# A two-layer graph kernel: one adjacency transpose moved, support halves, bias work and weight load reordered

## What was changed

- The DMA of half 0 of adjacency tile 1 is issued after the four transposes of the last block's pieces; before, it stood ahead of them.
- The load of W1 goes from among the x loads to behind the first adjacency loads; its split (ScalarE's high half, VectorE's low half), its transposes and GpSimd's scaling of it follow later.
- GpSimd adds the bias to blocks 0 to 3 first, and then does the scaling of W1 and the two reductions for the node softmax; before, the reductions and the scaling came first and block 3 followed `rsqrt(0)`.
- ScalarE writes support's high half of group 4 before it waits for block 0's row maximum, and group 5's before the high half of the first piece.
- VectorE computes block 0's row maximum before its last check of the adjacency, and W1's low half after that check.
- The Newton steps of the last two rows go from three operations on two columns to two operations for each column.

```diff
--- before.py
+++ after.py
@@ -287,8 +287,6 @@
             load_group(3)
             transpose_group(1)
             load_group(4)
-            sp.dma_start(w1_sb.rearrange("p (o d) -> p o d", d=D), w1.rearrange("(o p) d -> p o d", p=P)
-                         ).then_inc(w_loaded, 16)
             transpose_group(2)
             load_group(5)
             transpose_group(3)
@@ -300,15 +298,17 @@
             transpose_group(7)
             for h in range(2):
                 sp.dma_start(A[:, h, :], adj_halves[0, h]).then_inc(a_loaded[h], 16)
-            for s in range(2):
-                sp.wait_ge(w1_split, s + 1)
-                sp.dma_start_transpose(w16[:, s, :, :, :].rearrange("p o k n -> p (o k) n"), w1_halves[s]
-                                       ).then_inc(wt_loaded, 16)
+            sp.dma_start(w1_sb.rearrange("p (o d) -> p o d", d=D), w1.rearrange("(o p) d -> p o d", p=P)
+                         ).then_inc(w_loaded, 16)
             for b, (dest, source) in enumerate(((b0_sb, b0), (b1_sb, b1))):
                 sp.dma_start(dest[:, :], bass.AP(source.tensor, source.offset, [[0, P], [1, D]])
                              ).then_inc(b_loaded[b], 16)
             for h in range(2):
                 refill_adj(0, h, adj_halves[1, h])
+            for s in range(2):
+                sp.wait_ge(w1_split, s + 1)
+                sp.dma_start_transpose(w16[:, s, :, :, :].rearrange("p o k n -> p (o k) n"), w1_halves[s]
+                                       ).then_inc(wt_loaded, 16)
 
             def transpose_piece(i, b, w, first=False):
                 sp.wait_ge(p_split, W * i + w + 1)
@@ -353,9 +353,9 @@
             sp.wait_ge(u_stored, 16 * (NB // 2 - 1))
             load_transposed(0, pair_rows(0))
             store_pair(NB - 1, pair_rows(NB // 2 - 1))
-            load_transposed_half(1, 0, at_half)
             for w in range(W):
                 transpose_piece(NB - 1, 1, w)
+            load_transposed_half(1, 0, at_half)
             load_transposed_half(1, 1, at_loaded[1])
             sp.wait_ge(u_stored, 16 * (NB // 2))
             for w in range(W):
@@ -612,22 +612,22 @@
 
             pool.wait_ge(consts, 6)
 
-            pool.wait_ge(node_dve, 1)
-            nc.gpsimd.partition_all_reduce(small[:, 1:2], small[:, 0:1], P, RMAX).then_inc(node_pool, 1)
-            pool.wait_ge(node_act, 1)
-            nc.gpsimd.partition_all_reduce(small[:, 4:5], small[:, 3:4], P, RADD).then_inc(node_pool, 1)
-            pool.wait_ge(wt_loaded, 32)
-            nc.gpsimd.tensor_scalar(w16[:, 2, :, :, :].rearrange("p o k n -> p (o k n)"),
-                                    w16[:, 0, :, :, :].rearrange("p o k n -> p (o k n)"), 1.0 / HM_SCALE, None,
-                                    ALU.mult).then_inc(w1_scaled, 1)
             pool.wait_ge(b_loaded[0], 16)
             pool.wait_ge(b_loaded[1], 16)
             pool.wait_ge(x_split, NG)
             add_bias(0)
             add_bias(1)
             add_bias(2)
+            add_bias(3)
+            pool.wait_ge(wt_loaded, 32)
+            nc.gpsimd.tensor_scalar(w16[:, 2, :, :, :].rearrange("p o k n -> p (o k n)"),
+                                    w16[:, 0, :, :, :].rearrange("p o k n -> p (o k n)"), 1.0 / HM_SCALE, None,
+                                    ALU.mult).then_inc(w1_scaled, 1)
+            pool.wait_ge(node_dve, 1)
+            nc.gpsimd.partition_all_reduce(small[:, 1:2], small[:, 0:1], P, RMAX).then_inc(node_pool, 1)
+            pool.wait_ge(node_act, 1)
+            nc.gpsimd.partition_all_reduce(small[:, 4:5], small[:, 3:4], P, RADD).then_inc(node_pool, 1)
             rsqrt(0, 0, first=True)
-            add_bias(3)
             rsqrt(1, 1, first=True)
             with pool.Fori(2, NB - 3, 2) as i0:
                 for b in range(2):
@@ -749,8 +749,6 @@
                 high_support(g)
                 high_x(g + 3)
             high_x(7)
-            act.wait_ge(w_loaded, 64)
-            nc.scalar.activation(w1_halves[0], w1_sb, ACT.Copy, scale=W1_SCALE).then_inc(w1_split, 1)
             high_h(4)
             high_h(5)
             high_h(6)
@@ -763,20 +761,22 @@
             act.wait_ge(a_loaded[1], 16)
             negate(0, 2, first=True)
             negate(0, 3, first=True)
-            for h in range(2):
-                to_bytes(0, 0, h, first=True)
+            to_bytes(0, 0, 0, first=True)
+            act.wait_ge(w_loaded, 64)
+            nc.scalar.activation(w1_halves[0], w1_sb, ACT.Copy, scale=W1_SCALE).then_inc(w1_split, 1)
+            to_bytes(0, 0, 1, first=True)
             act.wait_ge(consts, 6)
             for l in range(2):
                 nc.scalar.activation(diagonal[:, l, :], ident[:, :], ACT.Copy, scale=BYTE_ONE * 256.0 ** l
                                      ).then_inc(diagonal_ready, 1)
 
+            high_support(4)
             act.wait_ge(negmax_ready, 1)
             exps(0, 0, 0)
-            high_support(4)
             exps(0, 0, 1)
+            high_support(5)
             act.wait_ge(w1_split, 2)
             high_part(0, 0, 0, first=True)
-            high_support(5)
             high_support(6)
             exps(0, 0, 2)
             high_support(7)
@@ -932,10 +932,6 @@
                 low_support(g)
                 low_x(g + 3)
             low_x(7)
-            dve.wait_ge(w1_split, 1)
-            nc.vector.scalar_tensor_tensor(out=w1_halves[1], in0=w1_sb, scalar=W1_SCALE, in1=w1_halves[0],
-                                           op0=ALU.mult, op1=ALU.subtract, accum_out=w1_guard[:, :]
-                                           ).then_inc(w1_split, 1)
             for g in range(NG // 2, NG):
                 low_h(g)
 
@@ -1070,8 +1066,14 @@
 
             for w in range(W):
                 mask_and_max(0, 0, w, first=True)
+                if w == W - 1:
+                    row_max(0, 0)
                 check(0, w, first=True)
-            row_max(0, 0)
+                if w == W - 1:
+                    dve.wait_ge(w1_split, 1)
+                    nc.vector.scalar_tensor_tensor(out=w1_halves[1], in0=w1_sb, scalar=W1_SCALE, in1=w1_halves[0],
+                                                   op0=ALU.mult, op1=ALU.subtract, accum_out=w1_guard[:, :]
+                                                   ).then_inc(w1_split, 1)
             dve.wait_ge(diagonal_ready, 2)
             low_support(4)
             low_support(5)
@@ -1271,10 +1273,14 @@
             link(nc.vector.tensor_scalar(ny[:, :].bitcast(I32), nv[:, :].bitcast(I32), -0.5, float(RSQRT_SEED), ALU.mult,
                                          ALU.add))
             for _ in range(RSQRT_STEPS):
-                link(nc.vector.tensor_tensor(nt[:, :], ny[:, :], ny[:, :], ALU.mult))
-                link(nc.vector.tensor_tensor(nt[:, :], nt[:, :], nvh[:, :], ALU.mult))
-                link(nc.vector.scalar_tensor_tensor(out=ny[:, :], in0=nt[:, :], scalar=1.5, in1=ny[:, :],
-                                                    op0=ALU.add, op1=ALU.mult))
+                for b in range(2):
+                    mark(nc.vector.scalar_tensor_tensor(out=nt[:, b:b + 1], in0=ny[:, b:b + 1], scalar=nvh[:, b:b + 1],
+                                                        in1=ny[:, b:b + 1], op0=ALU.mult, op1=ALU.mult))
+                join()
+                for b in range(2):
+                    mark(nc.vector.scalar_tensor_tensor(out=ny[:, b:b + 1], in0=nt[:, b:b + 1], scalar=1.5,
+                                                        in1=ny[:, b:b + 1], op0=ALU.add, op1=ALU.mult))
+                join()
             for b, total in enumerate((y, y2)):
                 dve.wait_ge(stored[b], 8 * (NB - 2))
                 nc.vector.tensor_scalar(obuf[:, b, :], total[:, :], meanvar[:, b, 0:1], ny[:, b:b + 1],
```

## The computation

```python
def layer0(x, adj, weight, bias, node_w, edge_w):
    node_att = softmax(x @ node_w, axis=0)
    h = x @ edge_w
    e = where(adj > 0, h @ h.T, -9e15)
    edge_att = softmax(e, axis=1)
    return adj * (node_att * edge_att) @ (x @ weight) + bias

def layer1(H, adj, W, b):
    A = adj + eye(N)
    d = sum(A, axis=0) ** -0.5
    return tanh((d[:, None] * A * d[None, :] @ H) @ W.T + b)

x = layernorm(x + layer0(x, adj, L0_gnn_weight, L0_gnn_bias, L0_gnn_node_w, L0_gnn_edge_w))
x = layernorm(x + layer1(x, adj, L1_gnn_W, L1_gnn_b))
```

## Where the time went without the edit

| what | value |
|---|---|
| time, median of 3 (lowest to highest) | 985.37 us (984.44 to 985.86) |
| the profiled execution: its own time; its span | 984.99 us; 983.2 us |
| TensorE busy (matmul) | 954.8 us, 97% |
| VectorE busy | 745.1 us, 76% |
| ScalarE busy | 612.1 us, 62% |
| GpSimd busy | 176.0 us, 18% |
| share of TensorE in the chain that ended last | 84% |
| mean granted TensorE clock | 0.995 |
| issue to landing, median: transpose of a piece (from `M`; from `X`) | 4.5 us; 4.4 us |
| issue to landing, least and most: half of adjacency tile 1 (2 transfers) | 7.2 us; 7.4 us |

### Its profile

The page is one execution under the profiler, slowest core; times in us unless marked ns, Lnnn a source line. Parts: engine busy times, 40 slices in busy tenths (PEclk is TensorE's granted clock), DMA queues, the critical chain, the costliest instruction groups (busy, mean ns, idle before and its releaser), DMA issues.

```text
span 983.2 us, 17035 instructions
## 1 busy us (share of the span) xinstructions
PE 954.8 (97%) x5248; PEld 510.8 (52%) x5248; DVE 745.1 (76%) x1878; ACT 612.1 (62%) x762; POOL 176.0 (18%) x495
## 2 busy tenths in 40 slices
PE   5999999999999999999999999999989999999995
PEld 3554555555555555555555555555544544444474
DVE  4689889898888989789898898988973444455476
ACT  5578888788788887887887878878842000000010
POOL 1002142131431213223132221323120000000000
PEclk9999999999999999999999999999999999999998
DMA  9959999899988999889998899988891344423401
GB/s 237 237 137 245 199 269 237 203 244 208 255 234 197 243 204 256 235 199 242 207 247 227 217 241 206 241 221 243 181 205 24 76 105 99 89 54 87 102 23 35
DMA packets 372067, 182.13 MB, mean 185 GB/s; under 512 B 352576, under 2 KB 361792, under 8 KB 361792
## 3 DMA queue, kind: packets, MB, share of 16 engines
q1 hardware_dynamic: 372032, 181.70, 76.4%
HBM read 72.35 MB, written 20.97 MB: 95 GB/s over the span
## 4 chain that ended last, share of the span: by engine, by line
PE 84%; DVE 3%; SPq 2%; DMA 1%; issue 1%; ACT 0%; DVEq 0%
PE s_E L447 30%; PE s_O L460 20%; PE s_E L505 19%; PE s_O L462 10%; PE s_E L497 2%; PE s_E L548 2%; DMA s_PT<-s_M 1%; SPq L319 1%; SPq L344 1%; SPq L348 0%; DMA s_PT<-s_X 0%; DVE s_junk L894 0%; DVE s_M L963 0%; DVE s_nt L1023 0%; DVE s_colsum L976 0%
## 5 line engine op out<-in xcount | busy, mean ns | idle before, releaser
L447 PE MATMUL s_E<-s_hT,s_hI 128*128 128x512 f16 x1536 | 337.1, 379 | 3.2 <-DVE s_piecemax L951 2.1
L460 PE MATMUL s_O<-s_sup,s_PT 128*128 128x512 f16 x1024 | 336.2, 380 | 3.1 <-DMA s_PT<-s_X 3.1
L462 PE MATMUL s_O<-s_sup,s_PT 128*128 128x256 f16 x1024 | 279.9, 273 | 0.0
L447 PEld LDWEIGHTS s_E<-s_hT,s_hI 128*128 128x128 f16 x1536 | 149.9, 98 | 181.9 <-issue 2.9
L505 PE MATMUL s_E<-s_M,s_hT 128*128 128x512 fp8e4 x896 | 197.5, 379 | 0.0
L702 ACT ACTIVATE s_M<-s_M,s_negmax 128x1024 f32<-128x1024 f32 x128 | 145.5, 1137 | 51.7 <-DVE s_negmax L958 51.7
L460 PEld LDWEIGHTS s_O<-s_sup,s_PT 128*128 128x128 f16 x1024 | 100.5, 98 | 124.9 <-issue 5.0
L894 DVE SCALAR_TENSOR_TENSOR s_junk<-s_A 128x1024 f16<-128x1024 f32 x128 | 159.5, 1246 | 0.0
L951 DVE CUSTOM_DVE_ANT_0 s_M<-s_E,s_negs 128x1024 f32<-128x1024 f32 x128 | 156.4, 1222 | 0.3 <-issue 0.3
L712 ACT ACTIVATE s_M<-s_M 128x1024 f16<-128x1024 f32 x96 | 101.5, 1057 | 65.4 <-DVE s_M L963 58.0
L505 PEld LDWEIGHTS s_E<-s_M,s_hT 128*128 128x128 f16 x896 | 87.7, 98 | 100.5
(11 more groups left out here) (129 smaller groups left out, 700.2 us busy)
## 6 DMA issues: line engine op xcount, KB each, us to landing
s_A<-in_adj_dram SPq DMA_DIRECT2D x64, 1024.0 KB, 5.2
adj<-s_U SPq DMA_DIRECT2D x16, 1024.0 KB, 5.0
s_x<-in_x_dram SPq DMA_DIRECT2D x8, 512.0 KB, 4.6
out_dram<-s_A SPq DMA_DIRECT2D x32, 128.0 KB, 1.7
s_PT<-s_M SPq DMA_TRANSPOSE x96, 4.5
s_PT<-s_X SPq DMA_TRANSPOSE x32, 4.4
s_M<-adj SPq DMA_TRANSPOSE x17, 7.1
s_PT<-in_L_gnn_edge_w_dram SPq DMA_DIRECT2D x1, 256.0 KB, 4.1
```

The source lines that it names most:

```text
L447: last = nc.tensor.matmul(E[w % NE][:, half * CH:(half + 1) * CH], hI[:, b, s, k, :], hT[:, m, k, col:col + CH], start=(n == 0), stop=(n = ...
L460: nc.tensor.matmul(O[b][:, :], PT[:, w, t * P:(t + 1) * P], sup[:, j, :], start=(j == 0), stop=False)
L462: last = nc.tensor.matmul(O[b][:, 0:D], PT[:, w, PC + t * P:PC + (t + 1) * P], sup[:, j, 0:D], start=False, stop=(j == NB - 1))
```

## Timing with the edit

Run time went down by 0.53%.

The kernel after takes 979.63 us in the median (979.29 to 981.49, 6 executions) against 985.01 us (984.44 to 985.86, 6 executions): a ratio of 0.9947, 95% interval 0.9937 to 0.9957, 5.4 us faster. The profiled execution's span went from 983.2 to 977.5 us.

The account below looks back on a forecast made before the run. TensorE, busy for 97% of the span, was taken to bound the kernel, so only its waits at layer 1's two ends could change. 3.3 us at the end plus 2.0 at the start gave 5.3 us, so 980.1 us, range 978.0 to 982.3.

Parts of the forecast that it names:

- TensorE's waits decide: Whole kernel: TensorE, busy for 97% of the span, bounds it; only its few waits at layer 1's ends can change.
- End of layer 1: Last product of layer 1: piece out 2.9 us earlier, slow matmuls 1.9 us, new wait 1.5 us; net gain 3.3 us.
- Start of layer 1: Waits of 1.10 us (support's split) and 1.34 us (mask) go, part given back at block 0's masks; net 2.0 of 2.4 us.
- The wait at 98 us and its cause: TensorE's 1.34 us mask wait ends a stretch of saturated VectorE, whose check takes 1.63 us, not 1.22, during GpSimd's bias.
- That the bias work would cost something at block 0's masks: Contention moves to block 0's masks at 52 to 58 us, with about 0.2 us to spare per piece; part given back.
- That support's high halves ahead of the exponentials take away the 1.10 us wait at 67 us: Scores of block 1: their 1.10 us wait for the support's split goes with support ahead of the exponentials.
- The Newton steps of the last two rows as 0: End of the kernel: the changed Newton steps are worth 0.
- The strongest way to the other side: Pause of 3 us or more before layer 2 costs 5 us, block 0's masks stretch 2.5 us; 987.5 us; slower: chance 0.02.

Follow-up runs that it names:

- The kernel with the longer pause: The kernel after with only the half of adjacency tile 1 put back ahead of the four transposed pieces; 984.07 us, ratio 0.9985.

## Looking back

### Why the prediction was right in its size, and which of its steps were not

The kernel became 5.4 us faster (985.01 to 979.63 us). The main cause is the place of one DMA transfer at the end of layer 1: with the half of adjacency tile 1 behind the last four transposed pieces and nothing else changed, the kernel took 982.37 us against 985.24 us beside it, 2.9 us, and from the last block's scores to layer 2 the trace went from 36.92 to 33.77 us. The second cause is when GpSimd adds the bias and scales W1: with only its old order put back, the changed kernel took 981.40 us, 1.8 us more, 1.5 us of it from block 2's scores to the last block's.

**TensorE's waits decide: right.** It is busy for 97% of either span with the same matmuls, and the stretches that became shorter are those with its waits and its slow clock.

**End of layer 1, forecast 3.3 us: right in mechanism and in sum, with each term somewhat too large.** It said that the piece would go out 2.9 us earlier, which takes away nearly all of the wait. The wait ahead of the last product fell from 3.12 to 0.52 us, 2.6 us. It added 1.9 us for slow matmuls behind the pause; measured 1.7 us: the granted clock was 0.55 for 3.8 us behind the pause of 3.12 us and stayed at 1.00 behind that of 0.52 us. It took off 1.5 us for a new wait for the half itself. The profile counts 0.81 us of idle time there, and layer 2 started 1.0 us later than it could have: its first matmul at 723.87 us, the last one of the product at 722.78, and two matmuls in a row there start 0.11 us apart. The sum is 2.6 + 1.7 - 1.0 = 3.3 us, so the errors of the terms cancel. The profile names a VectorE instruction for the new wait, but with the half split in two quarters, each with its own semaphore, the wait was gone and the kernel took 978.53 us: TensorE had waited for the landing. The half landed 6.7 us behind its issue, where the forecast took 7.2 to 7.4 us, which had been measured in its old place.

**Start of layer 1, forecast 2.0 us out of 2.4: right in sum, in part by luck.** Up to block 2's scores the change gave 0.58 us and from there to the last block's 1.52 us, together 2.1 us. But the wait for the support's split gave about half of what was counted for it, and the loss taken off for block 0's masks did not come; the two misses offset each other.

**The wait at 98 us and its cause, GpSimd beside VectorE: right.** With GpSimd at work from 86.40 to 92.27 us, four of VectorE's instructions took 1.63 to 1.78 us instead of 1.22, and TensorE then waited 1.34 us for a mask. In the kernel after none of this is there; with the old GpSimd order put back all of it is (1.35 us). One reading was off: the check of 1.63 us at 86.67 us, which the prediction laid to the bias, ran beside GpSimd's scaling of W1 (86.40 to 88.13 us), and the bias began at 88.21 us. From block 2's scores to the last block's the change gave 1.52 us.

**That the bias work would cost something at block 0's masks: wrong.** The masks took 1.22 us under it, as without it. Only a check beside it was slowed, from 1.22 to 1.76 us, and the row maximum came no later for it: the last mask started 10.70 us behind block 0's first scores, and 10.71 us in the kernel before. A mask reads one operand from PSUM and one from SBUF; a check, VectorE's test of the adjacency's values, reads two from SBUF. The Trainium skill, GPSIMD Engine Reference, section 1 Specifications, says that GpSimd's SBUF interfaces are shared with VectorE, with contention for VectorE instructions that have two SBUF inputs. The trace agrees on both sides: 1.76 us for the check, 1.22 us for the mask.

**That support's high halves ahead of the exponentials take away the 1.10 us wait at 67 us: wrong step.** The wait fell to 0.54 us only, and with ScalarE's old order put back it was 0.56 us, at the same place (21.72 against 21.71 us behind block 0's scores). So something else brought block 1's scores forward: block 0's row maximum, which ScalarE's exponentials wait for, was computed 11.97 us behind the start of its scores and not 13.00 us, because VectorE now does it ahead of its last check. The W1 split also moved out of the stage before it; no run had one of the two without the other, but block 0's masks start at the same distance from its scores in both kernels, which leaves the lead to the row maximum. Of 1.04 us gained at block 1's first piece 0.46 us was given back at its last, where the wait for a mask grew from 0.77 to 1.24 us: the mask stands in VectorE's order behind a full queue and the reduction for the node softmax, so TensorE merely waited later. 0.58 us was left.

**The Newton steps of the last two rows as 0: nearly.** From the seed to the scaling of the last two rows VectorE took 977.54 to 979.51 us before and 971.68 to 973.83 after, 0.18 us more: six pairs of short instructions replaced nine single ones.

**Not forecast: 0.38 us of the trace's difference before block 0's scores.** TensorE's first 12 matmuls took 4.38 us before and 4.12 after, and began at 10.47 and 10.33 us. That is ahead of the first changed instruction, the W1 load, which SyncE issued at 15.16 us in the kernel before. In the profiled executions of the three programs with the old W1 load the 12 matmuls took 4.38 to 5.20 us, in the five with the late one 4.05 to 4.66, and from the first support matmul to block 0's scores it was 30.01 to 30.08 and 30.04 to 30.16 us. So the late W1 load shows no gain there, and this part is chance as far as these runs tell. The slow ones among the 12 took 0.63 us, as the matmuls did at the lower clock at the end of layer 1. The Trainium skill, TensorE: Matmul & The Clock Gate, Part 1, says that the slow matmuls at a kernel's start are "run-variable". The trace agrees: 4.05 to 4.66 us in five programs that start alike.

The strongest way to the other side, a pause of 3 us or more ahead of layer 2 that slows the clock again, did not come: the profile shows 0.81 us of idle time there, and the granted clock stayed at 1.00.

### What to carry to other kernels

Where one engine issues all DMA transfers in order, put those that the bound engine needs first at the front, even if the next stage then waits: 4.85 us of issue ahead of a needed piece cost 2.6 us of wait and 1.7 us of clock, and the later transfer cost only 1.0 us, which splitting the transfer took away in part (0.6 us in the trace). Place GpSimd's elementwise work beside VectorE instructions that read one operand from PSUM (1.22 us here, with it and without it), not beside those with two SBUF inputs (1.63 to 1.78 us). A wait taken from the bound engine counts only when the next wait on it does not take it back: 1.04 us was won at one wait here, and 0.46 us of it lost at the next.

### What the runs showed of the hardware that was not expected

- The clock's price is not fixed: behind a pause of 3.12 us 1.7 us were lost, behind one of 3.40 us 2.8 us, with the lower clock granted for 3.8 and 5.5 us. The kernel with the longer pause also spread most in time (981.78 to 984.85 us over 10 executions, the kernel with the half alone 981.76 to 982.97 over 8), and its mean granted clock was 0.996 in the fastest execution and 0.993 to 0.995 in the nine others. That the spread comes from the clock is not shown: only one execution of each has a trace, and the kernel with ScalarE's old order, whose pause was 0.56 us, spread by 2.4 us over 4 executions.
- GpSimd pays for the contention too: one bias addition took 0.72 us at 105.77 us in the kernel before, where VectorE did nothing; four took 3.78 us (0.95 us each) beside two of VectorE's masks and a check, and three took 4.06 us (1.35 us each) beside instructions with two SBUF inputs. In these 4.06 us GpSimd did work that takes it 3 x 0.72 = 2.2 us alone, and VectorE some 2.4 instructions of 1.22 us, 2.9 us, by an estimate from the rows; together that is more than 4.06 us, so they slowed each other but did not simply take turns.
- The profile can name the wrong releaser: for layer 2's first matmul it named a VectorE write that had begun 2.65 us earlier, and the run with quarters showed that it was a DMA's landing. In the kernel before with only the half moved the profile named that DMA.
